# A four-layer graph network on 25,000 edges: the first layer by scans over sorted edges, and the dense third and fourth layer shared out over two attention phases

**Profile.** One profiled execution on the slowest core, in us unless ns is written; L12 is line 12 of the kernel. 1 busy time (PEld: TensorE's weight loads), 2 busy tenths in 40 slices (PEclk: granted clock), 3 DMA queues, 4 the chain that ended last, 5 costly groups with the idle time before them and its releaser, 6 DMA issues. The chain is left out here.

```text
span 6450.9 us, 77214 instructions
## 1 busy us (share of the span) xinstructions
PE 3255.0 (50%) x14028; PEld 2402.1 (37%) x14028; DVE 3346.7 (52%) x9118; ACT 2385.2 (37%) x7813; POOL 4137.4 (64%) x4005
## 2 busy tenths in 40 slices
PE   1136712374366133335997655397630244664665
PEld 0134412342344122224775444386630123443332
DVE  7454424442147013335996877676940575554544
ACT  0044313321123002224776888332420254564443
POOL 0175745476757566777732877475777377777777
PEclk9855555586555555557998787698875556776776
DMA  0595459733643794223777777597654594333432
GB/s 12 110 254 158 109 113 192 157 89 96 153 107 99 114 133 89 72 70 112 221 221 181 231 228 224 151 300 216 175 126 107 151 281 137 115 111 115 131 109 86
DMA packets 1414679, 944.74 MB, mean 146 GB/s; under 512 B 169250, under 2 KB 1306846, under 8 KB 1414418
## 3 DMA queue, kind: packets, MB, share of 16 engines
q1 hardware_dynamic: 999346, 568.73, 32.9%
q0 software_dynamic: 130384, 219.36, 15.6%
q10 hardware_dynamic: 284816, 155.37, 8.1%
HBM read 536.67 MB, written 457.15 MB: 154 GB/s over the span
## 5 line engine op out<-in xcount | busy, mean ns | idle before, releaser
L124 POOL DMA_INDIRECT att_got<-X1A,coli x392 | 467.7, 1193 | 323.9 <-DMA att_spare<-in_ident 188.7
L124 POOL DMA_INDIRECT n_sum_v<-EW,coli x392 | 385.8, 984 | 322.2 <-issue 114.2
L534 PE MATMUL n_sum_acc<-n_sum_v,n_sum_same 128*128 128x129 f32 x784 | 198.0, 434 | 605.2 <-DMA n_sum_v<-EW,coli 282.4
L124 POOL DMA_INDIRECT e_sum_v<-in_x,coli x196 | 194.6, 993 | 347.3 <-SPq L485 287.9
L534 PEld LDWEIGHTS n_sum_acc<-n_sum_v,n_sum_same 128*128 128x128 f32 x784 | 172.4, 324 | 630.8 <-issue 446.2
L1866 PE MATMUL att_d_ps_z<-Wzg,att_d_x_t 128*128 128x256 f32 x784 | 280.9, 521 | 227.3 <-ACT att_d_x_t L1876 115.9
L534 PE MATMUL e_sum_acc<-e_sum_v,e_sum_same 128*128 128x129 f32 x784 | 197.3, 436 | 352.4 <-issue 126.3
L534 PEld LDWEIGHTS e_sum_acc<-e_sum_v,e_sum_same 128*128 128x128 f32 x784 | 174.1, 328 | 376.9 <-issue 367.8
L1866 PEld LDWEIGHTS att_d_ps_z<-Wzg,att_d_x_t 128*128 128x128 f32 x784 | 196.4, 263 | 287.5 <-DVE att_d_z L1909 115.0
L124 POOL DMA_INDIRECT coli<-in_src_list,coli x196 | 248.5, 1268 | 68.1 <-issue 62.9
L124 POOL DMA_INDIRECT gat1sum_kept<-F,coli x196 | 203.9, 1040 | 124.7 <-POOLq L88 65.3
(11 more groups left out here) (463 smaller groups left out, 11587.9 us busy)
## 6 DMA issues: line engine op xcount, KB each, us to landing
X1A<-dense_rows SPq DMA_DIRECT2D x98, 272.0 KB
H<-dense_res SPq DMA_DIRECT2D x98, 264.0 KB
RAW<-gat1sum_sums ACTq DMA_DIRECT2D x49, 520.0 KB
gat1rows_rows<-RAW SPq DMA_DIRECT2D x49, 520.0 KB
RAW<-e_sum_sums ACTq DMA_DIRECT2D x98, 258.0 KB
RAW<-n_sum_sums ACTq DMA_DIRECT2D x98, 258.0 KB
e_sum_krow<-keys SPq DMA_DIRECT2D x98, 256.0 KB
n_sum_krow<-keys SPq DMA_DIRECT2D x98, 256.0 KB
```

What stands on the lines that cost most here:

```text
L124: return pool.indirect_dma_start(out, None, table, bass.IndirectOffsetOnAxis(ap=index, axis=0))
L534: m = pe.matmul(self.acc[s % 2][:, u, 0:self.w], self.same[:, s, u, :], self.v[:, s, u, :], start=True, stop=True)
```

**Old kernel.**

| | us |
|---|---|
| median of three runs (6422.13 to 6434.59) | 6422.41 |
| the profiled execution's own time | 6452.64 |
| its span in the profile | 6450.9 |
| POOL busy, 4,005 instructions | 4137.4 (64%) |
| DVE busy | 3346.7 (52%) |
| PE busy | 3255.0 (50%) |
| ACT busy | 2385.2 (37%) |
| first indirect transfer (start of the first layer) | 288.4 |
| first dense matmul of the attention layer | 2987.0 |
| gathers of the first attention, first and last start | 3478.6 to 4080.6 |
| gathers of the second attention, first and last start | 4789.8 to 5033.5 |

**Task.**

```python
def _hconv(x, W, b, node_idx, edge_idx, hw):
    x = x @ W.T
    D = jax.ops.segment_sum(hw[edge_idx], node_idx, num_segments=N_NODES)
    Dinv = jnp.where(D > 0, 1.0 / D, 0.0)
    Bdeg = jax.ops.segment_sum(jnp.ones_like(edge_idx, dtype=x.dtype), edge_idx, num_segments=N_EDGES)
    Binv = jnp.where(Bdeg > 0, 1.0 / Bdeg, 0.0)
    e = jax.ops.segment_sum(Binv[edge_idx][:, None] * x[node_idx], edge_idx, num_segments=N_EDGES)
    out = jax.ops.segment_sum(Dinv[node_idx][:, None] * e[edge_idx], node_idx, num_segments=N_NODES)
    return out + b
...
edge_index = jnp.stack([src, dst])          # node_idx = src, edge_idx = dst (sorted by dst)
x = _layernorm(x + L0(x, edge_index, ...))  # h = hconv(x); h = batchnorm(h); hconv(h)
x = _layernorm(x + L1(x, edge_index, ...))  # attention, elu, attention
x = _layernorm(x + L2(x, src, dst, ...))
x = _layernorm(x + L3(x, edge_attr_128, ..., src, dst))
```

**Change tried.** The first layer's sums become scans: gathered rows are turned so that a channel is a partition, VectorE runs a multiply-and-add scan along the sorted edges whose flag clears it at each new key, and the running sums are turned back and stored densely, one row per sorted position. Whoever needs a sum gathers the row of the last position of its key. For this the source order carries positions in the destination order, by two further sorts (one of three words, one of one word); the first sort takes two words. The fix, join and separate row phases of the first layer are gone. The rows of `x` by source are gathered while the source order is sorted, and the hyperedge weights beside the first edge stream. All filters run beside the second node stream. The dense third and fourth layer runs for 61 node groups beside the first attention and for 37 beside the second, interleaved by `side_by_side`.

```diff
+class Sorter:
+    def __init__(self, f, k):
+        self.k, w = k, k * SORT_F
+        self.words = f.sb("words", [P, 2, w])
+        self.signs = f.sb("signs", [P, 8, SORT_F])
+        self.signs_t = f.sb("signs_t", [P, 7, P])
+        self.turned = f.ps("turned", [P, -(-k // 2), 512])
+        self.turn = f.sem("turn")
+        self.turns = []
...
+        for level in range(1, 9):
+            a = words[:, cur, :].rearrange("p (a f) -> p a f", a=k)
+            b = words[:, 1 - cur, :].rearrange("p (a f) -> p a f", a=k)
+            step(dve.tensor_tensor(b, a, self.signs[:, level - 1, :].unsqueeze(1).to_broadcast([P, k, SORT_F]),
+                                   ALU.mult))
+            cur = 1 - cur
+            for m in reversed(range(level)):
+                compare(1 << m)
+        for level in range(9, 16):
+            turn_over(self.signs_t[:, level - 9, :])
+            for m in reversed(range(level - 8)):
+                compare(1 << m)
+            turn_over(None)
+            for m in reversed(range(8)):
+                compare(1 << m)
...
+def source_phase(nc, T, A, S, E):
+    with Phase(nc, "source") as f:
+        sorter = Sorter(f, 3)
+        bits = f.sb("bits", [P, 3, 2, SORT_F], I32)
+        key, off, prv, nxt, new = (f.sb(n, [P, SORT_F]) for n in ("key", "off", "prv", "nxt", "new"))
...
+        def _(pool):
+            for t in range(EDGE_TILES):
+                gather(pool, E.x[:, t, :], A["x"], S.coli[:, SRC, t:t + 1]).then_inc(picked, 16)
+            pool.wait_ge(picked, 16 * EDGE_TILES)
...
+            half = sorter.vector(dve, step)
...
+def side_by_side(eng, last, steps, per, last_b, steps_b, per_b):
...
+        taken = 0
+        for j in range(per):
+            for n, step in steps:
+                g = r * per + j + n
+                if 0 <= g < last:
+                    step(g // SLOTS, g % SLOTS)
+            while taken < (j + 1) * per_b // per:
+                for n, step in steps_b:
+                    g = r * per_b + taken + n
+                    if 0 <= g < last_b:
+                        step(g // SLOTS, g % SLOTS)
+                taken += 1
+    for r in range(-max(lead, lead_b), 0):
+        at(r)
+    whole = min((last - max([n for n, _ in steps] + [0])) // per, (last_b - max([n for n, _ in steps_b] + [0])) // per_b)
+    with eng.Fori(0, whole) as i:
+        taken = 0
+        for j in range(per):
+            for n, step in steps:
+                step(i * (per // SLOTS) + (j + n) // SLOTS, (j + n) % SLOTS)
+            while taken < (j + 1) * per_b // per:
+                for n, step in steps_b:
+                    step(i * (per_b // SLOTS) + (taken + n) // SLOTS, (taken + n) % SLOTS)
+                taken += 1
+    for r in range(whole, max(-(-last // per), -(-last_b // per_b))):
+        at(r)
...
+def edge_stream(nc, T, A, S, name, E=None, norm=None):
...
+        def _(pool):
+            if E:
+                for t in range(EDGE_TILES):
+                    gather(pool, E.hw[:, t:t + 1], A["hw"], S.coli[:, HYP, t:t + 1]).then_inc(picked, 16)
+                pool.wait_ge(picked, 16 * EDGE_TILES)
+            else:
+                r.pool_loop(pool, gathers=(x, T["HS"], HI, x_turned), ahead=0)
+        @block.vector
...
+            def add_up(i, s):
+                q = i * SLOTS + s
+                dve.wait_ge(x_turned if E else x_ready, done(q))
+                dve.wait_ge(backed, free(q))
+                seg.add_up(dve, i, s, ps_x[s % 2][:] if E else x_t[:, s])
+            pipelined(dve, r.iters, [(3, add_up), *(norm.vector_steps(dve) if norm else [])])
+            if not E:
+                return
...
+            half = sorter.vector(dve, step)
...
+def node_stream(nc, T, A, S, name, layer, beside):
...
+            if first:
+                r.pool_loop(pool, gathers=(x, T["ED"], EI, x_turned))
+                return
             r.prime_stores(pool)
-            if layer == 1:
-                r.pool_loop(pool, scatters=(res, T["X1"], SCS, NP_))
-            else:
-                r.pool_loop(pool, gathers=(own, A["x"], NOD, flag_set), scatters=(res, T["X1"], SCS, NP_),
-                            ahead=5)
+            ahead = 8
+            for q in range(-ahead, r.iters):
+                if q >= 0:
+                    r.scatter_group(pool, q, res, T["X1"], SCN, NP_)
+                g = q + ahead
+                if g < r.iters:
+                    r.gather_group(pool, g, x, T["ED"], EI, x_turned)
+                    pool.wait_ge(xb_ready, free(g))
...
+            def multiply(i, s):
+                q = i * SLOTS + s
+                pe.wait_ge(seg.summed, done(q))
+                pe.wait_ge(r.ready if first else ln.z_ready, two_behind(q))
+                for u in range(U):
+                    t = pe.matmul(ps_o[s % 2][:, u * C:(u + 1) * C], seg.sums[:, s, u * P:(u + 1) * P], w[:],
+                                  start=True, stop=True)
+                t.then_inc(product, 1)
...
+            run(dve, [(4, add_up)] if first else [
+                (0, lambda i, s: ln.offset(dve, i, s)),
+                (2, add_own),
+                (4, add_up),
+                (2, lambda i, s: ln.statistics(dve, i, s, z)),
+                (4, add_bias),
+                (2, lambda i, s: ln.aggregate(dve, i, s, r.tick)),
+            ], beside.vector_steps(dve))
...
-            pipelined(dve, iters, [(0, take_terms)], norm.vector_steps(dve) if norm else ())
+            side_by_side(dve, iters, [(8, take_terms)], norm.per, norm.groups, norm.vector_steps(dve), norm.per_b)
...
     T = {n: nc.dram_tensor(n, s, F32, kind="Internal").ap() for n, s in SCRATCH.items()}
-    raw = T["RAW129"]
     with ExitStack() as ctx:
         S = Tables(nc, ctx, A["ident"])
         sort_phase(nc, T, A)
         index_phase(nc, T, A, S)
-        if upto == "index":
-            return T
+        with ExitStack() as early:
+            E = Early(nc, early)
+            source_phase(nc, T, A, S, E)
+            edge_stream(nc, T, A, S, "e1", E=E)
         weights_phase(nc, A, S)
-        sum_pass(nc, T, S, "e1", 0, A["x"], SRC, C + 1, raw, "ones",
-                 norm=lambda f: NodeNorm(f, S, [A["x"]], S.b0[:], T["X1"], half=0))
-        fix_pass(nc, S, "e1fix", 0, raw, C + 1)
-        hyper_rows(nc, T, A, S, "e1rows", raw, T["E"], affine=False, half=0)
-        join_weights(nc, T, "e1join")
-        sum_pass(nc, T, S, "n1", 1, T["EW"], HYP, C + 1, raw,
-                 norm=lambda f: NodeNorm(f, S, [A["x"]], S.b0[:], T["X1"], half=1))
-        fix_pass(nc, S, "n1fix", 1, raw, C + 1)
-        node_rows(nc, T, A, S, "n1rows", raw, 1)
+        node_stream(nc, T, A, S, "n1", 1, lambda f: NodeNorm(f, S, [A["x"]], S.b0[:], T["X1"], half=0))
         batch_norm(nc, A, S)
-        if upto == "bn":
-            return T
-        sum_pass(nc, T, S, "e2", 0, T["X1"], SRC, C + 1, raw, "ones")
-        fix_pass(nc, S, "e2fix", 0, raw, C + 1)
-        hyper_rows(nc, T, A, S, "e2rows", raw, T["E"], affine=True, half=1)
-        join_weights(nc, T, "e2join")
-        sum_pass(nc, T, S, "n2", 1, T["EW"], HYP, C + 1, raw)
-        fix_pass(nc, S, "n2fix", 1, raw, C + 1)
-        node_rows(nc, T, A, S, "n2rows", raw, 2)
+        edge_stream(nc, T, A, S, "e2", norm=lambda f: NodeNorm(f, S, [A["x"]], S.b0[:], T["X1"], half=1))
+        node_stream(nc, T, A, S, "n2", 2, lambda f: Filter(f, T, A, S))
         if upto == "x1":
             return T
         dense_1(nc, T, A, S)
         attention_phase(nc, T, A, S, "att1", HEADS, T["X1A"], (T["XS"], T["XD"]),
-                        norm=lambda f: Dense2(f, T, S, out))
+                        norm=lambda f: Dense2(f, T, S, out, 0, 61, 8, 12))
         gat_sum(nc, T, S, "gat1sum")
-        fix_pass(nc, S, "gat1fix", 0, T["RAW260"], HC + HEADS)
+        fix_pass(nc, S, "gat1fix", T["RAW260"], HC + HEADS)
         gat_rows(nc, T, S, "gat1rows")
         if upto == "h2":
             return T
-        attention_phase(nc, T, A, S, "att2", 1, T["H2"], (T["HS"], T["HD"]), whole=True)
+        attention_phase(nc, T, A, S, "att2", 1, T["H2"], (T["GS"], T["HD"]),
+                        norm=lambda f: Dense2(f, T, S, out, 61, 37, 8, 8), whole=True)
         gat2_stream(nc, T, S)
```

More of the change, by code:

```diff
@@ L227, in _ @@
         @block.tensor
         def _(pe):
[L229 to L234, removed]
+            sorter.tensor(pe, stage, ident[:])
         @block.scalar
         def _(act):
-            act.wait_ge(stage, f.final_n)
-            act.dma_start(T["sorted"], words[:, f.final, :]).then_inc(out, 16)
+            act.wait_ge(stage, marks["sorted"])
@@ L240, in _ @@
+            act.dma_start(T["sorted"], sorter.words[:, marks["half"], :]).then_inc(out, 16)
             act.wait_ge(out, 16)
@@ L324, in index_phase @@
-        arr = f.sb("arr", [P, 14, SORT_F])
-        going = f.sb("going", [P, SORT_F])
+        words = f.sb("words", [P, 2, SORT_F], I32)
+        bits = f.sb("bits", [P, 2, 2, SORT_F], I32)
```

(218 more changed lines are left out.)

923 lines of the change are left out of this document (466 added, 457 removed).

**Effect.** Run time went down by 13.5%.

| | us |
|---|---|
| before, median of four runs (6422.13 to 6434.59) | 6424.84 |
| after, median of four runs (5550.67 to 5567.96) | 5564.43 |
| ratio, 95% interval | 0.8654 [0.8637, 0.8672] |
| profiled span before and after | 6450.9, 5566.0 |

The time fell by 860 us. Predicted were 5,590 us in a range of 5,480 to 5,760.

What follows compares the result with a forecast made beforehand. GpSimd's queue of indirect transfers was taken to bound the first layer. From 6422, 773 (first layer), 30 (first sort) and 45 (attentions, net) were subtracted, giving 5574, rounded up to 5,590 us, between 5,480 and 5,760.

Steps and rivals of the forecast that it cites:

- counting transfers at 1.27 us: First layer: 392 of 1,764 indirect transfers go, at 1.27 us each 498 us fewer; stages sum to 1,925 against 2,698, 773 less.
- its sort follows the scans, so VectorE ends last: First edge stream of the first layer: VectorE was to finish last, stage put at 290 us.
- the unaligned table that held the two node sums to the lower pace: Node sums of the first layer before: unaligned table blamed for 60 transfers per 100 us against 79; its removal counted as gain.
- The joins, put at about 60 us each: First layer before: two phases joining a table, to be removed at about 60 us each.
- The sort and index phases were put at 30 us less: First sort: two words instead of three were to save about 30 us net.
- The first attention was put at 90 us less: First attention: 392 gathers at 1.54 us each should fall towards 1.3 with 61 of 98 dense groups, about 90 us less.
- the second at 45 more: Second attention: 37 dense groups at about 6 us each nearly fit beside 196 gathers taking 244 us; 45 us charged.
- whatever the other engines do: Row stages of the first layer before: 79 transfers per 100 us, 1.27 us each, regardless of other engines' work.

**Why the prediction was right, and the step that missed.**

**The main cause.** The first layer is paced by GpSimd's queue of indirect transfers, and the change leaves 1,372 of its 1,764. It is shown from both sides: putting 196 scatters back into the second edge stream cost 236 us (1.20 us each), and taking 196 gathers out of the second node stream, with the edge filters' arithmetic gone too, gave 256 us (1.30 us each). Both are single runs, and the changed kernel's own runs lie up to 17 us apart. So the 392 transfers that the change removes are worth, by estimate, about 490 of the 860 us. That no other engine set the second node stream's pace is shown by taking the filters' arithmetic out: the kernel took 5556.83 us, a ratio of 0.8656 [0.8642, 0.8671] against 0.8654 [0.8637, 0.8672] with it. The filters, which rode beside two row phases before, cost no time beside this one.

The Trainium skill, page "DMA: Bandwidth & Descriptors", section "SWDGE vs HWDGE vs iDMA", says that a transfer issued from GpSimd has its descriptors computed in software on that engine. In the traces GpSimd is indeed busy for each transfer. They show besides that the time does not go with the bytes: 944 ns in the median for a gather of 4-byte weights and for one of 512-byte rows, and 0.3 us to the next.

**The rest of the gain.** The two joins are worth 79 us, measured by leaving them out of the kernel before. The split of the dense layers between the two attentions is worth 38 us by the medians (about 50 by the ratios), measured by undoing it. The sort and index phases gave 75 us by the traces. About 170 to 180 us are left. The view of waits (us in total, times, longest) puts about 78 of them inside the sums over nodes, where GpSimd waited for TensorE before it could reuse a buffer: 104.0 us in the kernel before, 25.8 us in the changed one.

```profile
POOL n_sum_v L124 <- PE n_sum_acc L534: 104.0, 25, 13.1
```

```profile
POOL n_x L124 <- PE n_ps_x L1373: 25.8, 19, 4.2
```

The other 100 or so lie between the stages: GpSimd's pauses from one stage's last transfer to the next one's first fell from about 200 us (without the joins) to about 105 (without the weights phase), as four fix passes and several starts and ends of phases went away. This part is read from the traces and was not taken apart by a run.

**Step by step.**

- The first layer was put at 773 us less by counting transfers at 1.27 us and adding each stage's extra. It gave 781 in the two profiled runs. That the two are so close is partly luck: the profiled run before was 28 us slower than its median, and the stages missed in both directions. They were forecast at 260 (source rows), 290 (first edge stream), 300 (first node stream), 285 (second edge stream) and 775 us (second node stream) and took 276, 260, 311, 290 and 767 (the last from its first gather at 1354.8 us). The weights phase (29 us) had only moved into the layer, and the forecast left it out of both sides.
- The first edge stream was put at 290 us because "its sort follows the scans, so VectorE ends last". VectorE did not end last. Its sort was over first, and it waited 57.4 us for the last of the 196 weight gathers, so GpSimd's queue set this stage too:

```profile
DVE e_split L1196 <- DMA early_hw<-in_hw,coli: 57.4, 1, 57.4
```

- The step that failed: "the unaligned table that held the two node sums to the lower pace". In the kernel before, without the joins and with rows of 512 instead of 516 bytes, the first node sum still issued 60 transfers per 100 us, and the kernel became 79 us faster, no more than the joins had taken. Nor was the pace one and the same: the first node sum, with a layer norm beside it, issued 60 per 100 us at 1000 us, and the second, with none, 73 and 70. The new first node stream, which also reads sums, still has a DMA share of 1.02 and takes 311 us for 196 transfers. The miss did not reach the total, because this stage was entered at 300 us and not at the plain pace of about 250. The joins, put at about 60 us each, were worth about 40 each.
- The sort and index phases were put at 30 us less and gave 75. The narrower sort gave 44. The term that was missing is the index phase, 31 us: before, VectorE waited 45.3 us there, since the keys were read back only after the table's zero-fill and a column of weights copied one element per row. Both went away, and the same wait is 5.4 us after. The view of waits of the kernel before, 185 to 262 us, had the line:

```profile
DVE index_new L359 <- DMA index_nxt<-keys: 45.3, 1, 45.3
```

- The first attention was put at 90 us less and gave 65, the second at 45 more and gave 24. Together they gave 41 against 45. That is luck: two terms, too large by 25 and by 21 us, cancelled. The dense groups did hold the gathers back, as forecast, but the first attention did not reach 1.3 us per gather. It took 1.37, because each gather still took 1,069 ns in the mean (1,193 before) beside 61 dense groups.
- A pace of 79 transfers per 100 us "whatever the other engines do" held only up to a point. It was read from the last row stage before; the other three issued 74 to 76. And with a third of the second node stream's transfers gone but the filters kept, the kernel took 5425.46 us and not 5,322: ScalarE's rows came late and GpSimd waited 102 us for them. The filters ride free at 15.2 us per group of four tiles, the pace of twelve transfers. Their own chain takes about 12.2 us, longer than eight transfers do (10.2 us at 1.27), so it set the pace when only eight were left. With their arithmetic gone too, eight transfers per group again ran at 78 per 100 us.

**What to carry to other kernels.**

Count what the busiest queue must issue, stage by stage, and price a rewrite by the entries that it removes: here that count and one number, 1.27 us, with an allowance for each stage, gave the first layer's gain within some 20 us (773 forecast, 781 in the profiled runs, about 753 if the slow profiled run before is set right), and each stage within 30. Work on other engines is free beside such a queue until its own chain per group is as long as the queue's; find that length before cutting the queue further. A slow stretch beside a full DMA share is not explained by the first odd thing in its access pattern; change that one thing and look at the pace. Ask of each stage which wait ends last, also when the total comes out right: here the totals hid one wrong reason, one stage that another engine ended, and two terms that cancelled.

**What was not expected of the hardware.**

- Gathers from the table of sums ran at a lower rate at the same full share: 180 to 193 GB/s at a share of 0.97 to 0.99 in the node sum of the kernel before, where the source gathers beside the same layer norm reached 256 GB/s at 0.97 (windows view of the kernel before, source sum and node sum):

```profile
300.00:400.00 100.00, 40.53 (x158) 34.95 (x157) 58.75 (x243) 48.61 (x120) 76.39 (x78) 0.50 0.97 256
...
1100.00:1200.00 100.00, 25.59 (x99) 22.22 (x100) 36.62 (x152) 30.65 (x76) 51.22 (x54) 0.50 0.99 180
```

  The same shows without a layer norm beside the sums: the second source sum (1600 us) issued 78 transfers per 100 us at a DMA share of 0.64, the second node sum (2200 us) 73 at 0.99, with fewer bytes moved.

```profile
1600.00:1700.00 100.00, 36.09 (x148) 32.40 (x147) 13.16 (x19) 11.42 (x19) 76.53 (x78) 0.55 0.64 152
...
2200.00:2300.00 100.00, 34.08 (x140) 29.74 (x138) 11.88 (x18) 10.45 (x18) 71.56 (x73) 0.52 0.99 133
```

  Row alignment is not the cause: with rows of 512 bytes the first node sum's share stayed at 0.96 to 0.99. By the way the inputs are drawn, about 55% of these row numbers are clipped to one and the same row; whether that is the cause stays open, as no run changed it.
- GpSimd's own time for a gather depends on its neighbours. Second attention: 945 ns in the mean with VectorE 3% busy (before), 1,060 ns with the dense groups beside it (after), both with a median of 944 or 945 and a longest of 1,007 and 1,963. The windows of the second attention before, and then after:

```profile
4800.00:4900.00 100.00, 0.00 (x0) 0.00 (x0) 3.48 (x20) 0.00 (x0) 75.62 (x81) 0.50 0.48 112
```

```profile
3980.00:4080.00 100.00, 62.48 (x216) 47.90 (x216) 79.97 (x271) 88.28 (x511) 78.06 (x73) 0.78 0.83 241
```

  The Trainium skill, page "SBUF — State Buffer", section "SBUF: two separate sides", says that some VectorE instructions hold a port which GpSimd needs to write descriptors. The longer times beside a busy VectorE are in line with that. The changed kernel's source stage separates VectorE from most other neighbours. From 250 to 300 us VectorE sorts and is 77% busy, ScalarE is idle and TensorE is 18% busy; from 400 to 448 us the same gathers run with every other engine idle and nearly the same DMA share (0.18 and 0.20). They take 1,053 ns in the mean beside the sort and 943 ns alone (windows view, then GpSimd's groups by line in the same two stretches). Which of VectorE's instructions do it, and whether through that port, is not shown.

```profile
250.00:300.00 50.00, 9.25 (x36) 6.85 (x36) 38.71 (x76) 0.00 (x0) 38.72 (x38) 0.50 0.18 49
400.00:448.00 48.00, 0.00 (x0) 0.00 (x0) 0.00 (x0) 0.00 (x0) 36.22 (x39) 0.50 0.20 52
```

```profile
L124 POOL DMA_INDIRECT early_x<-in_x,coli x38 | 40.0, 1053 | 11.6 <-issue 11.6
L124 POOL DMA_INDIRECT early_x<-in_x,coli x39 | 36.8, 943 | 11.9 <-issue 11.9
```
